# Two-layer graph network: part of the adjacency sum in high and low short-float parts

## The edit

In chunks 36 to 107 (groups 3 to 8), the last two blocks of every odd chunk are split by GpSimd into a high part, the block rounded to the short float type `float32r`, and a low part, the remainder rounded to it; `gated` is split likewise for the same blocks, once. TensorE sums high x high, high x low and low x high in place of the float32 product. The parts lie in memory that `early` uses later, so the loads ahead of layer 1 begin four chunks later and are grouped in eight steps in place of twelve. The epilogue's turn, r and heads come one unit later.

```diff
@@ -119,6 +119,11 @@
     assert D == P and NP * PC == NC and VU == 12 and NC * CB == NT and PU > SUPER
     EARLY = 2
     EH = 2 * EARLY
+
+    SB = CB // 2
+    SPLITS = 2
+    QX = (NG - 3) * NC
+    assert QS % 2 == 0 and NC % 2 == 0 and PC == 1
 
     with ExitStack() as ctx:
         def sb(name, shape, dt=F32):
@@ -178,7 +183,17 @@
             PX = PTL * D
             SCRATCH = 14 * PX
             scratch = sb0("scratch", [P, SCRATCH])
+            GS = NC // 2 * SB * D
+            HS = SB * PW
+            with ExitStack() as halves:
+                splits = halves.enter_context(nc.sbuf_tensor("splits", [P, 2 * GS + 2 * SPLITS * HS], F32R))
             early = sb0("early", [P, EARLY * N])
+            assert 2 * GS + 2 * SPLITS * HS <= EARLY * N
+            gated_hi = splits[:, 0:GS].rearrange("p (t d) -> p t d", d=D)
+            gated_lo = splits[:, GS:2 * GS].rearrange("p (t d) -> p t d", d=D)
+            adj_hi = [splits[:, 2 * GS + k * HS:2 * GS + (k + 1) * HS] for k in range(SPLITS)]
+            adj_lo = [splits[:, 2 * GS + (SPLITS + k) * HS:2 * GS + (SPLITS + k + 1) * HS] for k in range(SPLITS)]
+            adj_late = [ring_mem[:, (k + 1) * CHUNK - HS:(k + 1) * CHUNK] for k in range(RINGS)]
 
         x8 = [scratch[:, i * PX:(i + 1) * PX] for i in range(XB)]
         xn8 = [scratch[:, i * PX:(i + 1) * PX] for i in (4, 5)]
@@ -268,6 +283,8 @@
 
         chunk_full = [sem(f"chunk_full{s}") for s in range(RINGS)]
         chunk_summed = sem("chunk_summed")
+        gated_split = Steps(sem("gated_split"), ["hi", "lo"])
+        adj_split = Steps(sem("adj_split"), ["hi", "lo"])
         acc_copied = sem("acc_copied")
         epi_vec = Steps(sem("epi_vec"), [
             *(f"gpre{t}" for t in range(GT)), *(f"view2_{t}" for t in range(GT)),
@@ -320,6 +337,12 @@
         def start_of(e):
             return e * (NG - SUPER) * UG // (NG - 1)
 
+        def is_split(q):
+            return QS <= q < QX and q % 2 == 1
+
+        def split_nth(q):
+            return (q - QS) // 2
+
         HALVES = 2 * SLOTS1
 
         def half_at(i, h):
@@ -360,14 +383,15 @@
             load_chunk(2)
             load_piece(3)
             load_chunk(3)
-            ahead = [(s, v, w) for c in range(2) for s in range(EARLY) for v, w in LOADS[c]]
+            ahead = [(s, *LOADS[c][k:k + n]) for c in range(2) for s in range(EARLY) for k, n in ((0, 1), (1, 3))]
             for q in range(RINGS, QN):
                 if q % (SUPER * PC) == 0 and XB <= q // (SUPER * PC) + 2 < NP:
                     load_piece(q // (SUPER * PC) + 2)
                 load_chunk(q)
-                if q >= QN - 3 * NC and q % 2 == 0 and ahead:
-                    s, v, w = ahead.pop(0)
-                    load_units(s, s, v, w)
+                if q >= QX + RINGS and q % 2 == 0 and ahead:
+                    s, *units = ahead.pop(0)
+                    for v, w in units:
+                        load_units(s, s, v, w)
 
             for s in range(EARLY, SLOTS1):
                 for c in range(2):
@@ -419,6 +443,33 @@
                 for part in range(2):
                     row = 64 * c + 32 * part
                     pool.memset(pick[row:row + 1, c, :], 1.0).then_inc(ident_ready, 1)
+
+            def split_gated(m):
+
+                n = 2 * m + 1
+                here, late = slice(m * SB, (m + 1) * SB), slice((n + 1) * CB - SB, (n + 1) * CB)
+                pool.wait_ge(*piece_vec.at(n, "gated"))
+                pool.tensor_copy(gated_hi[:, here, :], gated[:, late, :]).then_inc(gated_split.sem, 1)
+                pool.wait_ge(gated_split.sem, gated_split.at(m, "hi"))
+                pool.tensor_tensor(gated_lo[:, here, :], gated[:, late, :], gated_hi[:, here, :].bitcast(F32),
+                                   ALU.subtract).then_inc(gated_split.sem, 1)
+
+            def split_adj(q):
+
+                k = split_nth(q)
+                hi, lo, late = adj_hi[k % SPLITS], adj_lo[k % SPLITS], adj_late[q % RINGS]
+                pool.wait_ge(chunk_full[q % RINGS], 16 * (q // RINGS + 1))
+                if k >= SPLITS:
+                    pool.wait_ge(chunk_summed, q - 2 * SPLITS + 1)
+                pool.tensor_copy(hi, late).then_inc(adj_split.sem, 1)
+                pool.wait_ge(adj_split.sem, adj_split.at(k, "hi"))
+                pool.tensor_tensor(lo, late, hi.bitcast(F32), ALU.subtract).then_inc(adj_split.sem, 1)
+
+            for m in range(NC // 2):
+                split_gated(m)
+            for q in range(QX):
+                if is_split(q):
+                    split_adj(q)
 
             def first_columns(n):
 
@@ -728,8 +779,20 @@
                 if part == 0 and c == 0 and g >= 3:
                     pe.wait_ge(acc_copied, g - 2)
                 for j in range(part * CB // parts, (part + 1) * CB // parts):
-                    mm = pe.matmul(acc0[g % 3], gated[:, c * CB + j, :], slot0[:, j, :],
-                                   start=c == 0 and j == 0, stop=c == NC - 1 and j == CB - 1)
+                    stop = c == NC - 1 and j == CB - 1
+                    if is_split(q) and j >= CB - SB:
+                        k, late = split_nth(q), j - (CB - SB)
+                        if late == 0:
+                            pe.wait_ge(gated_split.sem, gated_split.at(c // 2, "lo"))
+                            pe.wait_ge(adj_split.sem, adj_split.at(k, "lo"))
+                        b, cols = c // 2 * SB + late, slice(late * PW, (late + 1) * PW)
+                        hi, lo = adj_hi[k % SPLITS][:, cols], adj_lo[k % SPLITS][:, cols]
+                        pe.matmul(acc0[g % 3], gated_hi[:, b, :], hi, start=False, stop=False)
+                        pe.matmul(acc0[g % 3], gated_hi[:, b, :], lo, start=False, stop=False)
+                        mm = pe.matmul(acc0[g % 3], gated_lo[:, b, :], hi, start=False, stop=stop)
+                    else:
+                        mm = pe.matmul(acc0[g % 3], gated[:, c * CB + j, :], slot0[:, j, :],
+                                       start=c == 0 and j == 0, stop=stop)
                 if part == parts - 1:
                     mm.then_inc(chunk_summed, 1)
 
@@ -777,8 +840,8 @@
             events = {}
             for e in range(NG - 1):
                 at = start_of(e)
-                for later, part in ((0, lambda e: epi_mix(e, 0)), (1, lambda e: epi_mix(e, 1)), (15, epi_turn),
-                                    (17, epi_r), (18, epi_h)):
+                for later, part in ((0, lambda e: epi_mix(e, 0)), (1, lambda e: epi_mix(e, 1)), (16, epi_turn),
+                                    (18, epi_r), (19, epi_h)):
                     events.setdefault(at + later, []).append((part, e))
             units = (NG - SUPER) * UG
             for k in range(units):
```

## The program it belongs to

```python
# layer 0, on h = relu(layernorm(x))
gate = y[:, 1]                       # a hard two-way choice for each node
view1 = x_norm
view2 = (adj * gate[:, None] * gate[None, :]) @ x_norm
fusion_gate = sigmoid(concatenate([view1, view2]) @ Wg + bg)
fused = fusion_gate * (view1 @ W1 + b1) + (1 - fusion_gate) * (view2 @ W2 + b2)
x = x + layernorm(fused + h, g_out, b_out)
# layer 1, on h = relu(layernorm(x))
H = h @ W.T + b; s = H @ a_s; r = H @ a_r
att = softmax(where(adj > 0, leaky_relu(adj * s + adj * r.T), -9e15), axis=1)
x = x + att @ H
```

## Where the time went without the edit

| | |
|---|---|
| time of the profiled execution | 1536.87 us |
| its span | 1535.1 us |
| TensorE busy | 1466.4 us (96%) |
| VectorE busy | 1177.8 us (77%) |
| ScalarE busy | 967.8 us (63%) |
| GpSimd busy | 275.9 us (18%) |
| granted TensorE clock, mean | 0.989 |
| DMA, mean over the span | 220 GB/s |
| layer 0's sum ends | about 601 us |

### Its profile

One profiled execution on the slowest core, in us unless ns is written; L12 is line 12 of the kernel. 1 busy time (PEld: TensorE's weight loads), 2 busy tenths in 40 slices (PEclk: granted clock), 3 DMA queues, 4 the chain that ended last, 5 costly groups with the idle time before them and its releaser, 6 DMA issues.

```text
span 1535.1 us, 19918 instructions
## 1 busy us (share of the span) xinstructions
PE 1466.4 (96%) x6685; PEld 1047.3 (68%) x6685; DVE 1177.8 (77%) x1769; ACT 967.8 (63%) x1033; POOL 275.9 (18%) x125
## 2 busy tenths in 40 slices
PE   6999999999999997699999999999999999999998
PEld 3555544444444443488888888888888888888887
DVE  5666343433432867999999999999999999999980
ACT  3333111111110322699999999999999999999985
POOL 0000000000000000133333333333333333333320
PEclk9999999999999999699999999999999999999999
DMA  7999988888889988155555554445555555455500
GB/s 252 293 302 294 325 305 310 300 311 309 309 321 402 362 316 316 48 172 175 184 176 182 177 171 171 171 171 173 172 182 176 184 175 184 176 171 177 178 28 11
DMA packets 113613, 338.09 MB, mean 220 GB/s; under 512 B 8864, under 2 KB 58016, under 8 KB 95136
## 3 DMA queue, kind: packets, MB, share of 16 engines
q1 hardware_dynamic: 81888, 312.36, 58.0%
q10 hardware_dynamic: 31680, 25.17, 4.9%
HBM read 321.77 MB, written 15.73 MB: 220 GB/s over the span
## 4 chain that ended last, share of the span: by engine, by line
PE 71%; ACT 12%; issue 10%; DVE 6%; ACTq 0%; DMA 0%; DVEq 0%; POOLq 0%; POOL 0%; SPq 0%
PE psum L731 28%; PE psum L842 23%; PE psum L833 12%; ACT probT L618 4%; ACT early L609 3%; ACT stage L609 3%; PE psum L812 2%; PE psum L804 1%; PE psum L744 1%; ACT scratch L489 1%; DVE moments L889 1%; DVE scratch L1034 1%; ACT mask L555 1%; PE psum L758 1%; PE psum L763 1%
## 5 line engine op out<-in xcount | busy, mean ns | idle before, releaser
L842 PE MATMUL psum<-probT,feats 128*128 128x256 f32 x2304 | 554.7, 384 | 18.2 <-ACT probT L618 18.0
L731 PE MATMUL psum<-ring_mem,gated 128*128 128x512 f32 x1152 | 509.6, 594 | 0.9 <-DVE gated L1024 0.9
L842 PEld LDWEIGHTS psum<-probT,feats 128*128 128x128 f32 x2304 | 417.4, 190 | 80.7 <-ACT probT L618 32.3
L731 PEld LDWEIGHTS psum<-ring_mem,gated 128*128 128x128 f32 x1152 | 217.2, 191 | 248.2 <-issue 244.8
L618 ACT ACTIVATE probT<-psum 128x1024 f32<-128x1024 f32 x288 | 297.3, 1033 | 56.5 <-PE psum L833 56.5
L428 POOL TENSOR_SCALAR mask<-stage 128x1024 uint8<-128x1024 f32 x46 | 127.4, 2770 | 921.1 <-DVE maxes L1216 921.1
L428 POOL TENSOR_SCALAR mask<-early 128x1024 uint8<-128x1024 f32 x44 | 121.8, 2769 | 282.3 <-DVE maxes L1216 282.3
L833 PE MATMUL psum<-ident,early 128*128 128x128 f32 x1152 | 152.1, 275 | 9.8 <-ACT early L609 9.8
L833 PEld LDWEIGHTS psum<-ident,early 128*128 128x128 f32 x1152 | 134.2, 142 | 33.8 <-issue 14.1
L833 PE MATMUL psum<-ident,stage 128*128 128x128 f32 x1152 | 150.3, 274 | 2.6 <-ACT stage L609 2.4
L833 PEld LDWEIGHTS psum<-ident,stage 128*128 128x128 f32 x1152 | 132.5, 140 | 26.6 <-ACT stage L609 6.5
(11 more groups left out here) (120 smaller groups left out, 1382.6 us busy)
## 6 DMA issues: line engine op xcount, KB each, us to landing
ring_mem<-in_adj_cols_dram SPq DMA_DIRECT2D x144, 1024.0 KB, 6.2
early<-in_adj_dram SPq DMA_DIRECT2D x72, 768.0 KB, 5.6
stage<-in_adj_dram SPq DMA_DIRECT2D x72, 768.0 KB, 5.5
early<-in_adj_dram SPq DMA_DIRECT2D x72, 256.0 KB, 3.1
stage<-in_adj_dram SPq DMA_DIRECT2D x72, 256.0 KB, 3.1
scratch<-carry ACTq DMA_DIRECT2D x12, 768.0 KB, 8.5
carry<-scratch ACTq DMA_DIRECT2D x12, 512.0 KB, 9.8
scratch<-in_x_dram SPq DMA_DIRECT2D x12, 256.0 KB, 8.5
```

The costliest lines, as they stand in the source:

```text
L731: mm = pe.matmul(acc0[g % 3], gated[:, c * CB + j, :], slot0[:, j, :], start=c == 0 and j == 0, stop=c == NC - 1 and j == CB - 1)
L842: mm = pe.matmul(acc1[qs], feats[:, blk, :], probT[v % 2][:, j * 2 * P:(j + 1) * 2 * P], start=blk == 0, stop=blk == NT - 1)
```

## A guess before measuring

The prediction took TensorE to be the bound in the block sum: 1536.2 us before, less 15.3 us for cheaper products, plus 1.5 us for late GpSimd parts, gave 1522 us, range 1518 to 1534.

## Timing with the edit

Faster: a run takes 0.73% less time than it did.

The changed kernel took 1524.81 us (median of 4 runs, 1524.29 to 1526.43) against 1536.23 us before: a ratio of 0.9927, 95% interval 0.9915 to 0.9939, so 11.4 us less.

The account below looks back on a forecast made before the run.

Parts of the forecast that it names:

- TensorE bounds the sum, so its time reaches the end in full: Layer 0's block sum: TensorE is the bound, so time saved there reaches the end directly, layer 1 being untouched.
- One product costs 0.218 us, so 15.3 us are saved: Split blocks: three short-float products cost 0.65 us against 0.858, saving 15 us over 72 blocks, at worst 2 us.
- Cast and subtraction take 4.5 to 6 us and are now and then late, 1.5 us lost: GpSimd in odd chunks: parts mostly arrive within 5.4 us, sometimes late next to a carry load; 1.5 us deducted.
- Turning later costs nothing, as the epilogue has slack: Epilogue beside the sum: turning the features one unit later costs nothing, because the epilogue has slack.
- The early loads, moved into fewer chunks, cost nothing: Loads ahead of layer 1: they need nearly full bandwidth but find loaded chunks ahead, so cost nothing.
- The strongest way to slower, 7 us of GpSimd's work for a chunk and so 1557 us: Split chunks: TensorE waits about 1 us in each of 36, loses 36 us, wins 15; slower overall had chance 0.11.

## Looking back

### Why the prediction came out nearly right

The change was forecast to bring 1522 us, within 1518 to 1534; it brought 1524.8 us. The main cause of the outcome is TensorE's own time: six short-float products take 1.39 us where four float32 instructions took 1.72 us, 0.33 us less in each of 36 chunks, 11.9 us of a measured 11.4 to 11.8 us. With GpSimd making its parts but the float32 products kept, the kernel took 1537.0 us, so nothing else in the change brings time; with the short-float products kept and GpSimd's work left out for all but two chunks it took 1524.5 us, so nothing of the gain is lost to that work in the typical run.

- **TensorE bounds the sum, so its time reaches the end in full: right.** The last group's mix, the first work behind the sum, starts 11.79 us earlier, and from there both kernels need 932.3 us.
- **One product costs 0.218 us, so 15.3 us are saved: the step that missed.** It was taken from a float32 instruction on 256 columns. The product measured 0.231 us, which makes the term 11.9 us. (By the forecast's own price the term is 72 x (0.858 - 3 x 0.218) = 14.7 us; the 15.3 us in its sum would need 0.215 us a product.) Products of the same type stood in the trace, 0.275 us apart, and were used as a bound alone; the truth lay between. GpSimd's traffic isn't the reason (0.231 us with GpSimd idle), nor is the weight load (cut from 0.19 to 0.13 us without effect), nor a cost of switching between the types (with one product in three left out, the others still started 0.23 us apart). What makes a product in this type slower than a quarter of a float32 product, 0.215 us, stays open.
- **Cast and subtraction take 4.5 to 6 us and are now and then late, 1.5 us lost: too pessimistic.** They took 3.5 us, and the parts lay ready at least 2.5 us ahead in all 36 chunks. The 1.5 us weren't lost, and by luck this error went against the first: the product's term was 3.4 us too large, and the total only 2.4 us off.
- **Turning later costs nothing, as the epilogue has slack: right on the cost, wrong on why it matters.** The slack before was 9.0 us in the first eight epilogues. GpSimd's work stretched the chain of VectorE operations that the turn needs from 18.5 to about 22.5 us in most epilogues beside it, and to 27.2 us in one (0.75 us of that from a late load), which left 0.7 us. With the turn put back, the median stayed (1525.0 us), but one execution of four had TensorE wait 4.62 us for VectorE and took 1530.9 us. In that one the chain had grown by 8.6 us from GpSimd's work and by 4.15 us from a late load of `x`; it took both to make a wait of that size.
- **The early loads, moved into fewer chunks, cost nothing: right.** TensorE shows no wait for them between 440 and 590 us, where the DMA engines were busy 94% of the time.
- **The strongest way to slower, 7 us of GpSimd's work for a chunk and so 1557 us: right in direction, wrong in mechanism and size.** With cast and subtraction done twice the kernel took 1623.0 us. TensorE waited 5.9 us for GpSimd, and 73.0 us in seven epilogues for VectorE, whose operations stood behind GpSimd's; its lower clock behind these waits cost about 14 us more (an estimate). The forecast named that contention only as a thing that slows GpSimd, and not as one that starves the epilogue.

### What to carry to other kernels

Here a float32 product of 512 columns (0.858 us) gave way to three short-float ones (0.69 us), a fifth less, because an idle engine could make the parts ahead of time. Cost the product from instructions of the same type in the trace, not from a faster one. Before giving GpSimd work beside a VectorE chain that TensorE needs, measure that chain's slack: here 3.5 us of GpSimd work for every two chunks (6.5 us) ate about 4 of 9 us in most epilogues and 8 in the worst, and twice the work cost 98 us. Look at other things that use the same slack too, here a load that is sometimes late, and at the spread of the runs as well as the median: with the turn put back, the wait of 4.62 us struck in one execution of four. With one short-float product in three left out, one execution took 1508.4 us, 16.7 us less, as 72 x 0.231 = 16.6 us says, but the three others took 1513.9 to 1524.4 us.

### What the runs showed of the hardware

- A VectorE operation on four elements a lane took 2.00 us instead of 0.17 when it started inside a GpSimd subtraction, and ended with it; the batch statistics kept their 0.28 us. The Trainium skill's rule of the exclusive port pair ("SBUF — State Buffer", "SBUF: two separate sides") describes this; the size of the effect on a chain of short dependent operations was the surprise.
- The effect is lopsided here. GpSimd's subtraction took 2.40 us on average over all 36 chunks, 2.34 us at the least and 2.69 us at the most, while a chain of VectorE operations of 18.5 us grew to 22.5 us and once to 27.2 us.
- With GpSimd's work doubled, TensorE stood still for 9 to 13 us in each of seven epilogues, and behind each wait its granted clock was at the lower level: 0.50 from 281 to 284 us, after a wait of 9.22 us, with short-float products 0.43 us apart instead of 0.23 us.
- A float32 pass of 512 columns takes 0.858 / 4 = 0.215 us if a product is four passes, as the Trainium skill says in "FP8 and Floating Point Precision", section "TensorE Precision Notes". The trace fits that count, with two instructions of 0.429 us, and shows the single short-float product 8% above a quarter.
